# A transformer layer on one core: the front reordered, with 512-column warming, a buffer for each chunk, four adds moved to GpSimd and the output bias added in pieces

## What was changed

- Loads: ScalarE's queue issues the one-hot table ahead of the biases and no longer loads the cosines and sines (1 MB), which follow the weights in SyncE's queue. The clearing of stack rows moves to SyncE, buffers 0 and 1 first and buffer 2 later.
- SyncE stores group 1's parts, then loads stack 1, and only then stores groups 2 and 3 of the first two chunks. ScalarE issues its table loads (LOAD) earlier.
- Warming matmuls have 512 columns instead of 128, 24 and 10 of them instead of 48 and 24.
- Each chunk has its own xn and xnT, in probs, y_turned and acts; chunks 2 and 3 also have their own products of the rotation, in probs. Their sum is made by GpSimd (ADD). From its third unit the exponential waits for these.
- Two of four value chunks, two flips and the output bias, now in four pieces, move into step 3.

The core of the diff:

```diff
@@ -34,9 +34,9 @@
 HALF_IN = 8 * 16
 NM = 2
 MT = TPB // NM
-PART_OUT, REST_OUT = 8 * 16, 6 * 16
+PART_OUT, REST_OUT, NEXT_OUT = 8 * 16, 4 * 16, 4 * 16
 MAX_PARTS = 2
-WARM_FIRST, WARM_PROJ, WARM_SLOTS = 48, 24, 8
+WARM_FIRST, WARM_PROJ, WARM_SLOTS = 24, 10, 8
 NBUF = 3
 PBUF = 4
 ROW = C + 4
@@ -65,8 +65,8 @@
 M_LATE = 1
 
 S_BEFORE = [
-    [0, 0, 0, 0, 0, 0, 0, 0, 0, 0, 0, 0, 0, 2, 4, 5, 6, 7, 7, 10, 11, 12, 13],
-    [16, 16, 16, 16, 16, 17, 18, 20, 23, 24, 24, 27, 28, 28, 31, 35, 35, 36, 38, 41, 43, 47, 50],
+    [0, 0, 0, 0, 0, 0, 0, 0, 0, 0, 0, 0, 0, 1, 1, 4, 5, 8, 10, 12, 13, 13, 16],
+    [16, 16, 16, 16, 16, 17, 18, 20, 22, 24, 26, 27, 28, 28, 31, 35, 35, 36, 38, 41, 44, 47, 50],
     [52, 56, 56, 58, 59, 63, 66, 68, 72, 72, 75, 76, 76, 79, 79, 82, 82, 84, 86, 89, 91, 95, 98],
     [100, 104, 104, 106, 107, 111, 114, 116, 120, 120, 123, 124, 124, 127, 127, 130, 130, 132, 134, 137, 139, 143, 146],
     [148, 152, 152, 154, 155, 159, 162, 164, 168, 168, 171, 172, 172, 175, 175, 178, 178, 180, 182, 185, 187, 191, 194],
@@ -113,11 +113,11 @@
 FALLBACK = [("F", 0), ("F", 1), ("F", 2), ("F", 3), ("G", 0), ("G", 1), ("G", 2), ("G", 3)]
 
 PROLOGUE = [("LN",), ("XN", 0), ("XN", 1), ("XT", 0), ("VEC",), ("ZERO",), ("XN", 2),
-            ("PROJ", 0, 0), ("HI", 0, 0), ("REST", 0, 0), ("PROJ", 0, 1), ("XT", 1), ("MID", 0, 0), ("HI", 0, 1),
-            ("REST", 0, 1), ("LO", 0, 0), ("VP", 0), ("MID", 0, 1), ("LO", 0, 1),
-            ("PROJ", 1, 0), ("HI", 1, 0), ("REST", 1, 0), ("PROJ", 1, 1), ("XT", 2), ("XN", 3), ("MID", 1, 0), ("HI", 1, 1),
-            ("REST", 1, 1), ("LO", 1, 0), ("VP", 1), ("MID", 1, 1), ("LO", 1, 1), ("PROJ", 2, 0), ("PROJ", 2, 1),
-            ("XT", 3), ("VP", 2), ("PROJ", 3, 0), ("PROJ", 3, 1), ("VP", 3), ("FLIP", 0), ("FLIP", 1), ("BP",), ("LOAD",)]
+            ("PROJ", 0, 0), ("XN", 3), ("HI", 0, 0), ("REST", 0, 0), ("XT", 1), ("PROJ", 0, 1), ("LOAD",), ("MID", 0, 0),
+            ("HI", 0, 1), ("REST", 0, 1), ("LO", 0, 0), ("XT", 2), ("MID", 0, 1), ("LO", 0, 1),
+            ("PROJ", 1, 0), ("HI", 1, 0), ("REST", 1, 0), ("PROJ", 1, 1), ("XT", 3), ("MID", 1, 0), ("HI", 1, 1),
+            ("REST", 1, 1), ("LO", 1, 0), ("PROJ", 2, 0), ("MID", 1, 1), ("LO", 1, 1), ("ADD", 2, 0), ("PROJ", 2, 1),
+            ("PROJ", 3, 0), ("PROJ", 3, 1), ("VP", 0), ("ADD", 2, 1), ("ADD", 3, 0), ("ADD", 3, 1), ("VP", 1)]
 
 
 def after_unit(*places):
@@ -129,12 +129,13 @@
 
 
 EXTRAS = after_unit(
+    (0, 0, ("FLIP", 0), ("FLIP", 1)),
     *[(unit, 3, ("FLIP", j)) for unit, j in ((3, 2), (4, 3), (6, 4), (8, 5), (10, 6), (11, 7))],
-    (0, 1, ("HI", 2, 0), ("REST", 2, 0)), (0, 3, ("MID", 2, 0), ("HI", 2, 1)), (1, 1, ("REST", 2, 1), ("LO", 2, 0)),
-    (1, 3, ("MID", 2, 1)), (2, 1, ("LO", 2, 1)),
-    (5, 1, ("HI", 3, 0)), (6, 1, ("REST", 3, 0)), (7, 1, ("MID", 3, 0)),
-    (8, 1, ("HI", 3, 1), ("LO", 3, 0), ("REST", 3, 1)), (9, 1, ("MID", 3, 1)),
-    (10, 1, ("LO", 3, 1)),
+    (2, 3, ("HI", 2, 0), ("REST", 2, 0)), (3, 1, ("MID", 2, 0), ("HI", 2, 1)), (3, 2, ("REST", 2, 1), ("LO", 2, 0)),
+    (4, 1, ("MID", 2, 1)), (4, 3, ("LO", 2, 1)), (5, 1, ("VP", 2)),
+    (7, 1, ("HI", 3, 0), ("REST", 3, 0)), (8, 1, ("MID", 3, 0)),
+    (9, 1, ("HI", 3, 1), ("LO", 3, 0), ("REST", 3, 1)), (10, 1, ("MID", 3, 1), ("VP", 3)),
+    (11, 1, ("LO", 3, 1)), *[(unit, 1, ("BP", c)) for c, unit in enumerate((26, 29, 32, 35))],
     (45, 1, ("A", 0)), (46, 3, ("B", 0)), (47, 1, ("BN", 0, 0)), (47, 3, ("BN", 0, 1)),
     (53, 1, ("A", 1)), (54, 3, ("B", 1)), (55, 1, ("BN", 1, 0)), (55, 3, ("BN", 1, 1)),
     (56, 1, ("RS", 0, 0)), (56, 3, ("RS", 0, 1), ("RS", 0, 2)), (57, 1, ("RS", 0, 3), ("UB", 0)),
@@ -318,13 +319,15 @@
 
         pro = probs[:, :, :, :].rearrange("p a b c -> p (a b c)")
 
-        xn = [acts[:, i, :].rearrange("p (t c) -> p t c", t=CH) for i in range(2)]
-        xnT = [y_turned[:, i, :] for i in range(2)]
+        xn = [probs[:, 0, c, :].rearrange("p (t c) -> p t c", t=CH) for c in range(NCH)]
+        xnT = [y_turned[:, i, :] for i in range(2)] + [acts[:, i, :] for i in range(2)]
         rope_a, rope_b = token_rows[:, 0:CW], token_rows[:, CW:2 * CW]
+        late_a, late_b = [[[probs[:, 2 + j, 2 * c + i, :] for i in range(2)] for c in range(2)] for j in range(2)]
         qk_f = [token_rows[:, (2 + i) * CW:(3 + i) * CW] for i in range(2)]
 
         qk_of = [qk_f, qk_f, [y_raw[:, i, :] for i in range(2)], qk_f]
         qk_rest = [token_rows[:, (4 + i) * CW:(5 + i) * CW] for i in range(2)]
+        warm_b = part_all[:, 1, 1, 2, :]
         part_f = [[part_all[:, i, j, :, :] for j in range(2)] for i in range(2)]
         g_sb = y_raw[0:H, 0, 0:NV]
         r_sb = y_raw[0:H, 1, 0:NV // 2].bitcast(BF16)
...
@@ -510,6 +514,7 @@
                 sp.dma_start(x_sb[:, c * CH:(c + 1) * CH, :], x_tiles[:, c * CH:(c + 1) * CH, :]).then_inc(x_in[c], 16)
             for i, w in enumerate((Wq, Wk, Wv, Wp)):
                 sp.dma_start(w_attn[:, i, :], w[:, :]).then_inc(w_in, 16)
+            sp.dma_start(wide[:, 0:2 * T], c_wide[:, 0:2 * T]).then_inc(rope_in, 16)
 
             def store_part(c, i, groups, done):
                 sp.wait_ge(part_lo, 2 * c + i + 1)
@@ -533,6 +538,7 @@
 
             sp.dma_start(k_stack[M_ROW:CLEAR, :, :, :, :].rearrange("p a h b c -> p (a h b c)").bitcast(F32),
                          c_ones[:, :]).then_inc(ones_in, 16)
+            clear_rows(sp, 0, 2, zero_in[0])
             sp.wait_ge(vec_done, 2)
             for dst, vec in ((r_vec, r_sb), (g_vec, g_sb)):
                 sp.dma_start(dst[:, :], vec).then_inc(vec_out, 16)
@@ -589,14 +595,19 @@
                 load_q(0, 0, (c,), half_in[c])
                 sp.wait_ge(first_out[1], 16 * (c + 1))
                 load_k(0, 0, (c,), half_in[c])
-            store_parts(0, (1, 2, 3), parts_out[0])
-            store_parts(1, (1, 2, 3), parts_out[1])
+            for c in range(2):
+                store_parts(c, (1,), next_out)
             put_max(0, 0)
+            sp.wait_ge(next_out, NEXT_OUT)
+            sp.wait_ge(zero_in[0], 48)
+            load_stack(1)
+            for c in range(2):
+                store_parts(c, (2, 3), parts_out[c])
+            clear_rows(sp, 2, 1, zero_in[1])
+            put_max(0, 1)
             for c in range(2):
                 sp.wait_ge(parts_out[c], REST_OUT)
             sp.wait_ge(zero_in[1], 48)
-            load_stack(1)
-            put_max(0, 1)
             load_stack(2)
             for n in range(1, NG):
                 put_max(n, 0)
...
@@ -667,6 +679,15 @@
             pool.dma_start(fw[:, F4:2 * F4], fWu[:, :]).then_inc(fw_in, 16)
             pool.dma_start(fw[0:F4, 2 * F4:2 * F4 + C], fWd[:, :]).then_inc(fw_in, 16)
 
+            def add_halves(c, i):
+                n = 2 * c + i
+                pool.wait_ge(rope_half, 2 * n + 2)
+                if c == 2:
+                    pool.wait_ge(vec_out, 32)
+                else:
+                    pool.wait_ge(rest_done, 2 + i + 1)
+                pool.tensor_tensor(qk_of[c][i], late_a[c - 2][i], late_b[c - 2][i], ALU.add).then_inc(rope_done, 1)
+
             def take_first(c, i):
                 pool.wait_ge(part_hi, 2 * c + i + 1)
                 if c >= 1:
@@ -678,12 +699,14 @@
                 pool.tensor_tensor(part_f[i][c % 2][:, 2, :], qk_rest[i], part_f[i][c % 2][:, 1, :],
                                    ALU.subtract).then_inc(part_lo, 1)
 
-            def add_out_bias():
-                pool.wait_ge(bp_in, 16)
-                for c in range(NCH):
-                    pool.wait_ge(xn_done[c], CH)
-                bp_all = bass.AP(tensor=bp_row, offset=0, ap=[[C, P], [0, TT], [1, C]])
-                pool.tensor_tensor(x_sb[:, :, :], x_sb[:, :, :], bp_all, ALU.add).then_inc(xb_done, 1)
+            def add_out_bias(c):
+                if c == 0:
+                    pool.wait_ge(bp_in, 16)
+                    for i in range(NCH):
+                        pool.wait_ge(xn_done[i], CH)
+                x_c = x_sb[:, c * CH:(c + 1) * CH, :]
+                bp_all = bass.AP(tensor=bp_row, offset=0, ap=[[C, P], [0, CH], [1, C]])
+                pool.tensor_tensor(x_c, x_c, bp_all, ALU.add).then_inc(xb_done, 1)
 
             f_of = f_all[:, :].rearrange("p (n g c) -> p n g c", n=H // HG, g=HG)
 
...
@@ -778,15 +803,13 @@
         @block.scalar
         def _(act):
             act.dma_start(wide[:, 2 * T:], c_wide[:, 2 * T:]).then_inc(c_in, 16)
+            act.dma_start(onehot, c_onehot[:, :]).then_inc(t_in, 16)
+            act.dma_start(tab[:, :], table[:, :]).then_inc(t_in, 16)
             act.dma_start(bcol[:, 0:1], bq.rearrange("(p a) -> p a", a=1)).then_inc(c_in, 16)
             act.dma_start(bcol[:, 1:2], bk.rearrange("(p a) -> p a", a=1)).then_inc(c_in, 16)
-            act.dma_start(onehot, c_onehot[:, :]).then_inc(t_in, 16)
-            act.dma_start(tab[:, :], table[:, :]).then_inc(t_in, 16)
             act.dma_start(vmask, c_mask[:, :, :]).then_inc(t_in, 16)
```

(65 more changed lines are left out.)

## The computation

```python
# x: (2, 1024, 128) float32; 16 heads of width 8
x = x + attention(layernorm(x))     # q, k, v with biases; rotary q and k;
                                    # bucketed causal relative bias; softmax; @ Wp + bp
x = x + moe(layernorm(x))           # softmax router, top 2 of 8 experts, 512 places each,
                                    # rows over a full expert get a dense fallback
```

## Where the time went without the edit

| what | value |
|---|---|
| median of 3 runs | 480.16 us |
| time of the profiled execution | 479.62 us |
| its span in the profile | 477.5 us |
| PE busy | 395.1 us (83%) |
| DVE busy | 316.1 us (66%) |
| POOL busy | 255.9 us (54%) |
| ACT busy | 223.6 us (47%) |
| chain that ended last | PE 63%, DVE 19%, DMA 6%, issue 5% |

### Profiler output for the unedited kernel

One profiled execution on the slowest core, in us unless ns is written; L12 is line 12 of the kernel. 1 busy time (PEld: TensorE's weight loads), 2 busy tenths in 40 slices (PEclk: granted clock), 3 DMA queues, 4 the chain that ended last, 5 costly groups with the idle time before them and its releaser, 6 DMA issues.

```text
span 477.5 us, 7509 instructions
## 1 busy us (share of the span) xinstructions
PE 395.1 (83%) x2508; PEld 184.5 (39%) x2508; DVE 316.1 (66%) x726; ACT 223.6 (47%) x498; POOL 255.9 (54%) x232
## 2 busy tenths in 40 slices
PE   6888672789999999999998999999797458899910
PEld 2334340334343343444452533443233335466510
DVE  3318883587577678677787689887446638566614
ACT  1225110538676766675766775576782011233200
POOL 0306600564885685865858845868960534066660
PEclk9999896799999999999999999999997559899975
DMA  8722679523054060295310410000640102123118
GB/s 225 121 69 58 154 219 143 102 43 62 1 108 130 1 103 1 42 270 151 69 35 1 80 25 1 8 12 13 207 122 1 35 23 66 47 84 89 49 44 264
DMA packets 30570, 39.15 MB, mean 82 GB/s; under 512 B 4765, under 2 KB 25053, under 8 KB 30109
## 3 DMA queue, kind: packets, MB, share of 16 engines
q1 hardware_dynamic: 24058, 28.01, 24.9%
q10 hardware_dynamic: 4240, 6.52, 6.3%
q0 software_dynamic: 2240, 4.21, 2.9%
HBM read 30.26 MB, written 12.75 MB: 90 GB/s over the span
## 4 chain that ended last, share of the span: by engine, by line
PE 63%; DVE 19%; DMA 6%; issue 5%; POOL 3%; ACT 3%; SPq 0%; DVEq 0%; POOLq 0%; ACTq 0%
PE ps_av L1100 13%; PE ps_st L1071 11%; PE ps_slot L992 11%; DVE neg_max L1317 6%; DMA q_stack<-max_rows 4%; PE ps_slot L996 4%; PE ps_st L936 4%; PE ps_st L1174 3%; PE ps_slot L1184 3%; ACT probs L882 2%; PE ps_slot L1130 2%; PE ps_st L1176 2%; PE ps_slot L969 1%; PE ps_av L1176 1%; PE ps_st L1013 1%
## 5 line engine op out<-in xcount | busy, mean ns | idle before, releaser
L882 ACT ACTIVATE probs<-ps_st 128x512 f32<-128x512 f32 (+3 forms) x384 | 168.5, 494 | 107.3 <-PE ps_st L1071 105.0
L1317 DVE TENSOR_REDUCE neg_max<-ps_slot 128x1 f32<-128x640 f32 (+7 forms) x184 | 175.6, 989 | 62.1 <-PE ps_slot L996 59.8
L702 POOL TENSOR_TENSOR probs<-probs,f_all 128x960 f32<-128x960 f32 (+2 forms) x65 | 123.7, 1903 | 10.0 <-ACT probs L882 5.1
L1071 PE MATMUL ps_st<-q_stack,k_stack 128*128 128x512 bf16 (+3 forms) x384 | 104.1, 332 | 13.8 <-DMA q_stack<-max_rows 10.9
L992 PE MATMUL ps_slot<-k_stack,q_stack 128*128 128x512 bf16 (+3 forms) x384 | 100.5, 332 | 7.5 <-DVE neg_max L1317 6.1
L1100 PE MATMUL ps_av<-probs,v_all 128*9 128x512 f32 (+3 forms) x768 | 81.0, 495 | 2.0 <-POOL probs L702 1.6
L699 POOL TENSOR_SCALAR_AFFINE_SELECT probs<-probs 128x512 f32<-128x512 f32 x58 | 37.2, 641 | 62.7 <-ACT probs L882 62.5
L1071 PEld LDWEIGHTS ps_st<-q_stack,k_stack 128*128 128x128 bf16 x384 | 34.6, 98 | 86.2 <-ACT probs L882 52.7
L996 PE MATMUL ps_slot<-b_all,flip_b 128*128 128x240 bf16 (+2 forms) x288 | 65.4, 252 | 0.0
L992 PEld LDWEIGHTS ps_slot<-k_stack,q_stack 128*128 128x128 bf16 x384 | 35.9, 99 | 41.2 <-DVE neg_max L1317 12.9
L707 POOL DMA_INDIRECT slots<-token_rows,slot_no x32 | 33.2, 1038 | 32.1 <-DVEq L1505 24.2
(11 more groups left out here) (175 smaller groups left out, 408.5 us busy)
## 6 DMA issues: line engine op xcount, KB each, us to landing
q_stack<-q_parts SPq DMA_DIRECT2D x21, 192.0 KB
slots<-in_c_rows_dram SPq DMA_DIRECT2D x4, 528.0 KB, 10.6
probs<-slots SPq DMA_DIRECT2D x8, 264.0 KB, 2.7
parts<-in_c_rows_dram SPq DMA_DIRECT2D x4, 512.0 KB, 10.8
q_stack<-parts SPq DMA_DIRECT2D x4, 512.0 KB, 5.5
k_stack<-k_parts SPq DMA_DIRECT2D x14, 128.0 KB
q_parts<-part_all SPq DMA_DIRECT2D x16, 96.0 KB, 2.3
k_parts<-part_all SPq DMA_DIRECT2D x16, 96.0 KB, 1.9
```

The source lines that it names most:

```text
L702: pool.tensor_tensor(pr, pr, f_of[:, n % (H // HG), :, fo:fo + hi - lo], ALU.mult).then_inc(near_done, 1)
L882: act.activation(probs[:, u % PBUF, g, c0:512], ps_st[:, ST_NO[what] % 3, c0:512], ACT.Exp, scale=SCALE).then_inc(exp_done, 1)
L1071: pe.matmul(ps_st[:, i % 3, c0:512], k_stack[:, n % NBUF, kt // CH, g, kt % CH * P:(kt % CH + 1) * P], q_stack[:, n % NBUF, qb, g, c0:512] ...
L1317: dve.tensor_reduce(neg_max[:, t // MT, heads[0]:heads[-1] + 1, t % MT], src, AX.X, ALU.max, negate=True).then_inc(slot_used, 1)
```

## On the chip

New time over old: 0.9553, so faster.

The changed kernel takes 459.21 us (median of 10 runs, 456.38 to 460.82) against 480.51 us (477.94 to 482.23): the ratio is 0.9553, with a 95% interval of 0.9526 to 0.9581, so 21.3 us less.

A forecast was written before the change was run, and what follows sets the result against it. In the first 104 us one chain of waits, with no engine at its limit, was taken as the bound. Gains of 8, 10 and 11 us sum to 29, less 6 given back: 457 us predicted, range 447 to 468.

The forecast's parts named there:

- Warming, 8 us forecast: Before the first transposes: with 24 and 10 warming matmuls they start near 21 us instead of 29.03, 8 us less.
- VectorE, 10 us forecast: On the chain to the first maxima: four adds (about 7.2 us) and two value chunks leave VectorE, some 10 us less.
- The maxima's landing, 11 us forecast: First maxima's DMA: landing takes 3 to 4 us instead of 14.61, with four stores ahead and tables loaded earlier.
- Given back, 6 us forecast: Loss from moved flips, values and bias pieces, first loads meeting table traffic, and stores behind a stack load: 6 us.
- The route to slower: First units: ScalarE stalls on stores queued behind the stack load, losing all 29 us and more, 484 us; chance slower 0.02.

## Looking back

### Why the prediction was right, and where its steps were off

The forecast was 457 us in a range of 447 to 468; measured were 459.2. The sum was 29 us gained and 6 given back; measured were 23.8 us at the first exponential and 3.1 given back.

**Main cause.** The front of the kernel was one chain of waits with no engine at its limit, and the change shortened two pieces of it: the first row maxima are sent at 57.4 us instead of 70.5, and the exponential follows 5.3 us behind them instead of 16.0. Together that is 23.8 us; 3.1 of them are given back later, which leaves the 20.7 us by which the span shrank. The 13.2 us at the maxima fall into two parts. With the change but the old warming the maxima were sent at 61.8 us, 8.7 earlier than in the kernel before; the short warming adds 4.4. In time, everything but the short warming gave 16.6 us (480.5 to 463.9) and the warming the last 4.7. Put alone into the kernel before, the short warming made it 9.6 us faster (470.7 us, with a wide interval of 5.9 to 13.5), and the earlier issue of ScalarE's tables and clearing 6.9 us (473.4 us). These prices depend on what else is in the kernel, so they do not add up to the whole. Not run alone were the weights ahead of the cosines (ScalarE had them at 10.89 us instead of 16.96), the bias addition out of VectorE's way, and the two value chunks moved.

**Warming, 8 us forecast: right in direction, too small at the transposes, too large at the end.** The forecast had the transposes near 21 us, from 0.4 us for each 512-column warming matmul. Its own price already gives about 18 (29.0, less the 24.4 us that the 72 old matmuls took, plus 34 at 0.4). The first 24 did take 0.4 each (they ended at 10.96 us), but the ten of the second loop took 0.23 each and the matmuls of the vectors between the loops 1.46 us instead of 2.73, and the transposes started at 15.5. But these 13.5 us did not reach the end either: with the old warming put back, the changed kernel took 463.9 us, only 4.7 more. The forecast missed a new wait between the two. The change put the clearing of two stack buffers, about 1.7 MB, ahead of the store of two small vectors in SyncE's queue; the store landed after 16.4 us instead of 1.6, and ScalarE, which waits for it before it loads its tables, stood for 12.35 us.

**That new wait could be moved but not removed.** Two kernels put the clearing elsewhere. With it behind the store and SyncE's table loads, the store landed in 3.0 us, but ScalarE stood 10.2 us in the issue of its own table load, the first stack half came late, and the time was 460.3 us. With it in GpSimd's queue and issued 5.4 us earlier, the last quarter of x, which is in SyncE's queue, arrived 15.6 us later (its statistics started at 25.20 us instead of 9.65), and the time was 461.1 us. The clearing moves 1.7 MB but takes, by the estimate from this last kernel, 13 us of all sixteen DMA engines; in the changed kernel they are full from 12 to 28 us, at a share of 0.87 to 1.47 and only 86 to 166 GB/s. So the order in the queue decides what waits, and the engines' time that something waits. In neither kernel were the first maxima sent earlier. No kernel left the clearing out, so how much of the stall it would have saved is open. The Trainium skill says of queues ("Trainium Kernel Development and Optimization", Key Constraints) that DMAs issued from SyncE, ScalarE and GpSimd run on the same 16 engines and interleave, and that a second issuing engine saves issue time only. This case's runs agree that the engines are shared: x waited 12.90 us while the clearing was in another engine's queue.

**VectorE, 10 us forecast: right in size, 9.1 measured, but not for the reason given.** The forecast took four adds of the second batch (7.2 us) and two value chunks off the chain. With the change and the old warming, the stretch from the first rotation to the first score maximum fell from 28.6 to 19.5 us. In the changed kernel itself that gain is covered by the new wait: the same stretch took 31.3 us. The step that failed is to take the length of an instruction as its own. Put back on VectorE in the changed kernel, the four adds took 3.5 us, not 7.1, sent the maxima 1.25 us later, and the time was 460.3 us, 1.1 more and inside the interval. The longest add, 4.36 us in the kernel before, ran beside GpSimd's 4.50 us addition of the output bias and ended 0.6 us after it, while an add of the same shape takes 0.69 elsewhere. So about half of the 7.1 us appears to have left with the bias addition, which the forecast gave no price, and not with the adds; no kernel moved the bias addition alone. The Trainium skill has a mechanism for it ("SBUF — State Buffer", SBUF: two separate sides): a VectorE instruction with two inputs from SBUF and a GpSimd instruction that reads SBUF contend for one port pair, which the first holds for its whole instruction while the other blocks. The start and end times of these two fit that.

**The maxima's landing, 11 us forecast: 10.7 measured, right for one of its two reasons.** The forecast named twelve stores ahead in the same queue, and ScalarE's tables and clearing, 4 MB. With eight of the stores put back ahead of the maxima the time stayed (458.5 us, first exponential 0.8 us later), so those are not the cause. With the 4 MB alone issued 14 us earlier in the kernel before, the longest landing fell from 14.6 to 7.1 us, the exponential followed the maxima by 11.3 us instead of 16.0, and the kernel was 6.9 us faster. The 4 MB were a cause; the step from 11.3 to the 5.3 us of the changed kernel, where they go out 15 us earlier still and in parts, was not taken apart.

**Given back, 6 us forecast, 3.1 measured.** From the first exponential to the last maxima 2.2 us are lost, and 0.9 from there to the end. The forecast's reason, the value chunks, flips and bias pieces moved behind that point, fits but was not tested. The route to slower, ScalarE held by stores behind a stack load, exists in the trace, an 8.42 us landing that ends at 72.0 us, but ScalarE waited only 1.82 us for it, and with the eight stores ahead, where that wait is gone, the time was the same.

So the good agreement is partly luck: up to the sending of the maxima 18 us were forecast and 13.2 came, because a wait that the forecast did not have took 9.5 of the 13.9 us that the short warming had gained at the transposes. Offsetting errors hid it: the transposes came 5.5 us earlier than forecast, and 3.1 us were given back instead of 6.

### What to carry to other kernels

Follow each gain along the chain from mark to mark (first transposes, first rotation, first maxima, first exponential, end), since a wait that is shortened hands its time to the next: here 15.7 us at the first rotation became 13.2, then 23.8, then 20.7. Before moving a bulk transfer, add up the time it takes on the DMA engines and find a stretch that has it; in this case a new place in the queue, and another queue, only moved the collision. And check a strikingly long instruction against its siblings of the same shape: look at what ran beside it before you count its whole length as its own.

### What the runs showed of the hardware

- From 16 to 28 us of the changed kernel, with mainly the clearing of rows in flight, the DMA engines were full (share 0.87 to 0.96) at 86 to 127 GB/s, while loads of other shapes reached 339 GB/s from 8 to 12 us; counted in bytes, the clearing looked cheap.
- Issuing can block: ScalarE spent 10.23 us in the issue of one 1.5 MB table load with the clearing and SyncE's tables in flight (share 0.99 to 1.17 from 24 to 36 us), and 0.91 us for the same load in the changed kernel.
- TensorE stood from 26.5 to 36.3 us in the changed kernel; the granted clock was 0.50 from 32 to 40 us, and the first two matmuls after the wait took 2.08 us instead of 1.12: of the two levels, 1.2 GHz instead of 2.4. Ten warming matmuls of 512 columns at full clock took 2.32 us, where 24 of 128 columns had taken 5.81: in that loop a matmul four times as wide took about the same time, 0.23 against 0.24 us.
